# A 16-bit read of the weight words on VectorE, later residuals, and a first MLP staggered by half a chunk

**Profiler page.** One profiled execution on the slowest core, in us unless ns is written; L12 is line 12 of the kernel. 1 busy time (PEld: TensorE's weight loads), 2 busy tenths in 40 slices (PEclk: granted clock), 3 DMA queues, 4 the chain that ended last, 5 costly groups with the idle time before them and its releaser, 6 DMA issues.

```text
span 859.1 us, 14664 instructions
## 1 busy us (share of the span) xinstructions
PE 808.1 (94%) x4864; PEld 421.8 (49%) x4870; DVE 637.7 (74%) x1488; ACT 525.2 (61%) x1082; POOL 202.0 (24%) x276
## 2 busy tenths in 40 slices
PE   5987899899898899999999999999999999989997
PEld 3544664677576544344333433333333423257776
DVE  6786498755745889798987988999888884056563
ACT  4655345475563444566644776665666777957675
POOL 3799458710541133021000000000000000012120
PEclk9999999999899999899987999999999999999999
DMA  6201310200045111301011000000000000000000
GB/s 193 66 13 56 115 65 0 66 2 2 1 121 142 42 40 47 74 15 34 16 39 31 7 10 15 2 14 16 1 2 1 2 1 2 2 1 3 26 2 25
DMA packets 20318, 28.14 MB, mean 33 GB/s; under 512 B 3805, under 2 KB 14557, under 8 KB 19809
## 3 DMA queue, kind: packets, MB, share of 16 engines
q1 hardware_dynamic: 18338, 26.74, 10.6%
q10 hardware_dynamic: 872, 0.16, 0.1%
q0 software_dynamic: 1024, 0.13, 0.1%
HBM read 19.80 MB, written 4.21 MB: 28 GB/s over the span
## 4 chain that ended last, share of the span: by engine, by line
PE 74%; DVE 10%; POOL 8%; issue 3%; DMA 2%; ACT 1%; POOLq 0%; ACTq 0%; SPq 0%; DVEq 0%
PE psum L1745 17%; PE psum L1856 16%; PE psum L1839 15%; PE psum L1818 14%; PE psum L1593 2%; DVE xn L1291 2%; PE psum L1841 2%; PE psum L1802 2%; DVE mpart L1515 2%; PE psum L1820 2%; POOL normed L957 2%; DVE fg L1480 1%; POOL half L945 1%; POOL X L948 1%; POOL rest L937 1%
## 5 line engine op out<-in xcount | busy, mean ns | idle before, releaser
L1227 ACT ACTIVATE prob<-psum 128x512 f32<-128x512 f32 (+3 forms) x640 | 298.0, 562 | 158.1 <-PE psum L1839 87.8
L1515 DVE TENSOR_REDUCE mpart<-psum 128x1 f32<-128x512 f32 (+3 forms) x640 | 350.0, 602 | 51.0 <-PE psum L1818 25.2
L1856 PE MATMUL psum<-prob,vaug 128*9 128x512 f32 (+3 forms) x1280 | 151.2, 539 | 0.0
L1745 PE MATMUL psum<-hidH,fw 128*128 128x512 f32 x288 | 117.8, 409 | 4.4 <-issue 3.9
L1745 PE MATMUL psum<-hidL,fw 128*128 128x512 f32 x288 | 114.8, 399 | 0.0
L1490 DVE TENSOR_TENSOR hidL<-fg,hidH 128x512 fp32r<-128x512 f32 x64 | 44.4, 696 | 60.9 <-ACT hidH L1188 60.9
L1818 PE MATMUL psum<-ks_early,qs_early 72*128 72x512 bf16 (+1 forms) x224 | 79.7, 377 | 5.7 <-DVE mpart L1515 2.9
L1839 PE MATMUL psum<-qs_early,ks_early 74*128 74x512 bf16 (+3 forms) x224 | 81.4, 379 | 1.5 <-ACT prob L1227 1.0
L1818 PE MATMUL psum<-ks_early,qs_late 72*128 72x512 bf16 (+1 forms) x224 | 79.1, 358 | 2.3 <-DMA qs_late<-part_rows 1.2
L1839 PE MATMUL psum<-qs_late,ks_early 74*128 74x512 bf16 (+3 forms) x224 | 71.6, 358 | 0.3
L1593 PE MATMUL psum<-mw,XT 128*128 128x512 f32 x128 | 66.7, 603 | 0.4
(11 more groups left out here) (189 smaller groups left out, 1267.8 us busy)
## 6 DMA issues: line engine op xcount, KB each, us to landing
fraw<-in_mlp_w SPq DMA_DIRECT2D x11, 256.0 KB, 2.8
fw<-fraw SPq DMA_DIRECT2D x11, 256.0 KB, 2.3
qs_early<-part_rows SPq DMA_DIRECT2D x24, 96.0 KB
ks_early<-part_rows SPq DMA_DIRECT2D x6, 384.0 KB
qs_late<-part_rows SPq DMA_DIRECT2D x24, 96.0 KB
ks_late<-part_rows SPq DMA_DIRECT2D x6, 384.0 KB
rope<-in_rope SPq DMA_DIRECT2D x8, 256.0 KB, 3.7
part_rows<-qparts SPq DMA_DIRECT2D x12, 128.0 KB, 3.2
```

The lines of the kernel that those rows point to most:

```text
L1227: e.activation(prob[:, slot, lo:CH], psum[:, b, lo:CH], ACT.Exp, scale=SCALE).then_inc(read[b], 1)
L1515: e.tensor_reduce(mpart[:, s % 2, hh, t, k:k + 1], psum[:, b, 0:n], AX.X, ALU.max).then_inc(read[b], 1)
L1745: m = e.matmul(psum[:, b, :], wt, act, start=i == 0, stop=i == n - 1)
L1856: i = e.matmul(psum[32 * hh:32 * hh + DK + 1, b, lo:CH], vaug[:, k, G * g + hh, :], prob[:, slot, lo:CH], start=k == 0, stop=last, skip_gr ...
```

**Old kernel.**

- profiled execution, its own time: 860.88 us
- its span: 859.1 us
- PE busy: 808.1 us (94%)
- DVE busy: 637.7 us (74%)
- ACT busy: 525.2 us (61%)
- POOL busy: 202.0 us (24%)
- moment of barrier 0 (MLP 1 starts): about 158.4 us
- moment of barrier 1 (its maxima row ends): about 278 us
- chain that ended last: PE 74%, DVE 10%, POOL 8%

**Task.**

```python
x = x + 0.5 * moe(norm(x))        # 8 experts of 128x128, top-1, gate = largest probability
x = x + ssm(norm(x))              # inside it the input is normalized a second time, and its residual is the once normalized x
x = x + 0.5 * moe(norm(x))        # same weights
x = x + 0.5 * mlp(norm(x))
x = x + attn(norm(x))             # 16 heads of 8, causal
x = x + 0.5 * mlp(norm(x))        # same weights

def mlp(x):                       # weights are -1, 0 or 1, with a scale per output
    h = silu(x @ w1.T * s1) * (x @ w2.T * s2)      # 128 -> 512
    h = gelu(h @ h1.T * t1)                        # 512 -> 512
    h = gelu(h @ h2.T * t2)                        # 512 -> 512
    return h @ w3.T * s3                           # 512 -> 128
```

**Change tried.** Three things are changed. The weights are no longer rounded and subtracted: they are copied by a DMA to another place in DRAM, loaded from there straight into `fw` in two halves, and DVE takes the maximum over the low 16 bits of each word (11 instructions, after the "bscale" stage of the last chunk); ACT's, POOL's and the reloading DMAs' share of the check is gone, and with it `fraw` and `lowdiff`. The "residual" stages of all four chunks come after the "aggr" stage of the last chunk on POOL. In the first MLP the chunks start one after the other: the GLU of chunk c+1 goes between the hidden layers of chunk c, and the last two stages of chunk c between those of chunk c+1.

```diff
     if stage == "residual":
-        return [(GPS, 4300, [(DVE, ("apply", "inner", *a))])]
+        return [(GPS, 4300, [(DVE, ("apply", "inner", *a)), (GPS, ("aggr", "outer", NC - 1))])]
...
     if stage == "lowpart":
-        n, = a
-        return [(SPQ, 450, [("in", "mlp")] + ([(SPQ, ("reload", n - 2))] if n >= 2 else []), 3000), (SCA, 630, [(SPQ, key)]),
-                (GPS, 1300, [(SCA, key)] + ([(DVE, ("lowpart", n - 2))] if n >= 2 else [])), (DVE, 700, [(GPS, key)])]
+        return [(DVE, 600, [("in", "mlp"), (DVE, ("bscale", NC - 1))])]
...
+    def staggered(steps, beside):
+        def part(c, n, side):
+            for _ in range(n):
+                plan.run(next(steps[c]))
+                if side:
+                    next(beside, None)
+                    next(beside, None)
+
+        part(0, HB, False)
+        for c in range(NC):
+            if 2 <= c + 1 < NC:
+                part(c + 1, MLP_IN, False)
+            for n in range(2 * HB):
+                part(c, 1, c > 0)
+                if n == 1 and c:
+                    part(c - 1, 2, c > 1)
+                if c + 1 < NC and HB // 2 <= n < 3 * HB // 2:
+                    part(c + 1, 1, False)
+        part(NC - 1, 2, True)
+        for _ in beside:
+            pass
...
-    mlps(mlp, begin(), 2)
+    staggered(mlp, begin())
     plan.barrier(1)
...
+            e.dma_start(weight_rows, dram["mlp_w"]).then_inc(sem["fw_rows"], 16)
+            e.wait_ge(sem["fw_rows"], 16)
+            for w in (slice(0, NFW // 2), slice(NFW // 2, NFW)):
+                e.dma_start(fw[:, w].bitcast(F32), weight_rows[:, w]).then_inc(sem["fw_in"], 16)
...
             def lowpart(n):
-                e.wait_ge(sem["lowdiff"], n + 1)
-                e.tensor_reduce(lowmax[:, n:n + 1], lowdiff[:, n % 2, :], AX.X, ALU.max, apply_absolute_value=True).then_inc(sem["lowred"], 1)
+                e.wait_ge(sem["fw_in"], 32)
+                words = fw[:, CH * n:CH * (n + 1)].bitcast(mybir.dt.uint16)
+                e.tensor_reduce(lowmax[:, n:n + 1], words[:, 0:2 * CH:2], AX.X, ALU.max).then_inc(sem["lowred"], 1)
```

More of the change, by code:

```diff
@@ L77 @@
 FILL, FILL_GAP = 220, 800
-LANDING = {"x0": 3.8, "x1": 6.8, "x2": 9.5, "x3": 10.5, "first": 4.3, "experts": 8.5, "rows": 5, "params": 14, "cols": 4.5, "ssm": 17, "mlp": 23}
+LANDING = {"x0": 3.8, "x1": 6.8, "x2": 9.5, "x3": 10.5, "first": 4.3, "experts": 8.5, "rows": 5, "params": 14, "cols": 4.5, "ssm": 17, "mlp": 45}
 class Plan:
@@ L297, in stage_jobs @@
         return [(PE, 950, powers), (SCA, 500, [(PE, key)], 0, [key + (0,)])]
-    if stage == "reload":
-        return [(SPQ, 450, [(GPS, ("lowpart", *a))], 2500)]
     if stage == "lowpart":
-        n, = a
-        return [(SPQ, 450, [("in", "mlp")] + ([(SPQ, ("reload", n - 2))] if n >= 2 else []), 3000), (SCA, 630, [(SPQ, key)]),
-                (GPS, 1300, [(SCA, key)] + ([(DVE, ("lowpart", n - 2))] if n >= 2 else [])), (DVE, 700, [(GPS, key)])]
+        return [(DVE, 600, [("in", "mlp"), (DVE, ("bscale", NC - 1))])]
     simple = {"decay_exp": lambda: [(SCA, 2200, [("in", "params")]), (DVE, 200, [(SCA, key)])],
@@ L356, in late_jobs @@
             i = plan.glu_place[key]
-            return [(PE, 1000, [(DVE, ("enter", layer, c)), *[(SPQ, ("reload", n)) for n in range(NFC)], *ring]),
+            return [(PE, 1000, [(DVE, ("enter", layer, c)), ("in", "mlp"), *ring]),
                     (SCA, 640, [(PE, key)] + ([(DVE, plan.glu_place[i - 2])] if i >= 2 else [])),
@@ L485, in check_steps @@
 def check_steps():
-    steps = [[("lowpart", (n,), ()), ("reload", (n,), ())] for n in range(NFC)]
+    steps = [[("lowpart", (n,), ())] for n in range(NFC)]
     return steps + [[("lowmax", (), (ANY,))], [("lowflag", (), ())]]
@@ L662, in build @@
     part_rows = nc.dram_tensor("part_rows", [NC, 2, PARTS, DK, NH, CH], BF16, kind="Internal").ap()
+    weight_rows = nc.dram_tensor("weight_rows", [P, NFW], F32, kind="Internal").ap()
     scratch = nc.dram_tensor("kernel_rows", [S, 2 * P], F32, kind="Internal").ap()
@@ L670, in build @@
         read = [ctx.enter_context(nc.semaphore(f"read{b}")) for b in range(8)]
-        signals = ("x_in0 x_in1 x_in2 x_in3 ld_first ld_experts ld_rows ld_params ld_cols ld_idx ld_steps ld_bias ld_ssm ld_att ld_raw0 ld_raw1 fw_in0 fw_in1 k_out k_in ld_mix diag "
+        signals = ("x_in0 x_in1 x_in2 x_in3 ld_first ld_experts ld_rows ld_params ld_cols ld_idx ld_steps ld_bias ld_ssm ld_att fw_rows fw_in k_out k_in ld_mix diag "
                    "k_ones0 k_ones1 k_ones2 k_ones3 rope0 rope1 krows0 krows1 krows2 krows3 kparts0 kparts1 kparts2 kparts3 "
@@ L675, in build @@
                    "krow_clear bias_clear xsum hsum rest1 rests halves moe normed residual ebias ebias_sub decay_exp dt_exp dt_clip rate_exp rates loga_exp neg_decay "
-                   "loga_scaled clipped loga powers decays carry0 carry tanh_z zs scan y2 rounded lowdiff lowred lowtop lowall "
+                   "loga_scaled clipped loga powers decays carry0 carry tanh_z zs scan y2 lowred lowtop lowall "
                    "scales scales1 in_high tanh keep_high keep_low keepv gelu_high hid_low down rope_sum part0 rest0 part1 parts ones_v "
@@ L715, in build @@
         mirror = sb("mirror", [P, P])
-        lowdiff = sb("lowdiff", [P, 2, CH])
-        fraw = sb("fraw", [P, 2, CH])
         mw = sb("mw", [P, E * D])
@@ L858, in skew @@
                 e.dma_start(toep[:], skewed).then_inc(sem["k_in"], 16)
[L860 to L865, removed]
-                e.wait_ge(sem["lowdiff"], n + 1)
-                e.dma_start(fw[:, CH * n:CH * (n + 1)].bitcast(F32), fraw[:, n % 2, :]).then_inc(sem[f"fw_in{n % 2}"], 16)
             def rope_load(c):
@@ L912, in out_store @@
                 e.dma_start(yout[:, tile_rows(c), :], X[:, tile_rows(c), :]).then_inc(sem["y_out"], 16)
-            does = {"skew": skew, "lowpart": raw_in, "reload": reload, "rope": rope_load, "ones": ones, "rsplit": rsplit, "loadk": loadk, "loadq": loadq, "out": out_store}
+            does = {"skew": skew, "rope": rope_load, "ones": ones, "rsplit": rsplit, "loadk": loadk, "loadq": loadq, "out": out_store}
             for stage, *args in plan.engines[SPQ]:
@@ L966, in skewed_carry @@
                 e.memset(carry[:, :, 0:1], 0.0).then_inc(sem["carry"], 1)
[L968 to L973, removed]
             def phase(n):
@@ L1006, in rows_out @@
                     e.dma_start(qs[s % QS][KR + r:KR + r + 1, :, :], mrow[G * r:G * (r + 1), s % 2, :]).then_inc(sem[f"mrows{s % QS}"], 16)
-            does = {"aggr": aggr, "mix": mix, "sum": total, "residual": residual, "skew": skewed_carry, "lowpart": lowpart,
+            does = {"aggr": aggr, "mix": mix, "sum": total, "residual": residual, "skew": skewed_carry,
                     "phase": phase, "keep": keep, "rsum": rsum, "rest": rest_of, "rsplit": rsplit, "rows": rows_out}
@@ L1133, in spread_out @@
                 e.activation(by_state[:].rearrange("p n t -> p (n t)"), psum[:, b, 0:NT * S], ACT.Copy).then_inc(read[b], 1)
-            def rounding(n):
-                e.wait_ge(sem[f"ld_raw{n % 2}"], 16 * (n // 2 + 1))
-                e.activation(fw[:, CH * n:CH * (n + 1)], fraw[:, n % 2, :], ACT.Copy).then_inc(sem["rounded"], 1)
             def phase(n):
@@ L1238, in _ @@
                     "decay_exp": decay_exp, "step_exp": step_exp, "rate_clip": rate_clip, "powers": two_powers, "decays": decays,
-                    "krow": krow_out, "conv_in": conv_in, "reverse": reverse, "state": state, "conv_out": conv_out, "tokens": tokens_out, "spread": spread_out, "lowpart": rounding, "phase": phase,
+                    "krow": krow_out, "conv_in": conv_in, "reverse": reverse, "state": state, "conv_out": conv_out, "tokens": tokens_out, "spread": spread_out, "phase": phase,
                     "enter": enter, "glu": glu, "keep": keep, "keepv": keepv, "hid": hid, "down": down, "xcopy": xcopy, "rsum": rsum,
@@ L1445, in phase @@
                 if n == 0:
-                    e.wait_ge(sem["fw_in0"], 16 * ((NFC + 1) // 2))
-                    e.wait_ge(sem["fw_in1"], 16 * (NFC // 2))
+                    e.wait_ge(sem["fw_in"], 32)
                 e.drain().then_inc(sem["phase"], 1)
```

**After the run.** Run time went down by 1.6%.

The changed kernel took 840.77 us (median of five runs, 839.59 to 847.36), against 857.24 us for the kernel before in the same comparison: a ratio of 0.9839, with a 95% interval of 0.9806 to 0.9872. The forecast was 838 us with a range of 829 to 849. In a second comparison, made beside two other kernels, the same kernel took 844.74 us against 856.27, a ratio of 0.9882 (0.9841 to 0.9923). The two intervals overlap.

A forecast was written before the change was run, and what follows sets the result against it. Up to barrier 0 the prediction took POOL, not TensorE, as the bound; in the first MLP TensorE waits for DVE's GLUs. Gains of 9 + 2 + 1.5 + 7 = 19.5 us gave about 838 us, range 829 to 849.

The forecast's parts named there:

- 12.5 ahead of barrier 0: Stretch before the first MLP: 9 us from POOL's relief, 2 from the Ysb copy, 1.5 in the second MoE.
- POOL as the bound, and 9 us for taking residuals and a subtraction of the old weight check off it: Ahead of the last chunk's rstd: POOL limits; moving residuals and dropping one subtraction frees 13 us at most, counted as 9.
- DVE would be the next limit: Same stretch: DVE, busy for 72% of it, becomes the limit, so 9 us are counted of 13 at most.
- 2 us from Ysb's copy no longer waiting behind a weight rounding on ACT: In the SSM: ACT's Ysb copy stands behind a rounding that waited 3.49 us for weights; without it some 2 us go.
- the new reductions fit DVE's gaps around the SSM: Around the SSM: the eleven DVE reductions fit into DVE's gaps; no time of their own was counted.
- The reductions cost the same as before: Weight check on DVE: the eleven reductions stay as many and about as long.
- 1.5 us in the second MoE: Second MoE: a nearly full POOL loses two subtractions of 1.3 us, worth 1.5 us.
- The terms were treated as a plain sum: Whole kernel: the gains 9, 2, 1.5 and 7 us were added to 19.5.
- 7 us from the stagger of the first MLP: First MLP: only chunk 0's GLU stands alone, others hide under hidden layers; 7 us net.
- 4 us at the start: Start of the first MLP: TensorE waits for one chunk's GLU instead of a pair's; 4 us gained.
- 7 in the second pair: Second pair of chunks in the first MLP: their GLUs hide under hidden layers; 7 us gained.
- less 4 for uncovered changes of layer: End of the first MLP: changes of layer within a single last chunk, which nothing covers well, cost 4 us.

**Why the total was right, and where two of its terms were wrong.**

**The main cause.** The kernel got 16.5 us faster (857.24 to 840.77 us), mainly because the stretch ahead of the first MLP, in which GpSimd (POOL) was the busiest engine, lost the work that held it back: barrier 0 came at 147.4 us in place of 158.5, which is 11.1 of these 16.5 us. With the weight check and the late residuals alone, and the first MLP in its old pairs, the barrier came at 146.9 us and the kernel took 844.8 us against 858.07; next to the whole change on one chip it took 845.89 against 844.74. The medians leave about 1 us for the stagger.

**How much of the total is luck.** The forecast was 19.5 us: 12.5 ahead of barrier 0 and 7 in the first MLP. The traces show 11.1 and 0.9, so 12.0. The 4.5 us that the medians have beyond that come from no term; the five runs of the changed kernel spread from 839.59 to 847.36 us, with a mean granted clock from 0.990 to 0.979, and in the second comparison the same kernel was 11.5 us faster than before, not 16.5. That 840.77 is so near to 838 is thus partly luck; that it lay inside 829 to 849 is not, since the front alone leads to 844.8 us.

**POOL as the bound, and 9 us for taking residuals and a subtraction of the old weight check off it.** Right. The last chunk's 1/sqrt(variance) came at 70.57 us in place of 80.93, 10.4 earlier. The three residuals that had stood ahead of it (for the last of them 3.1 us for four `normed` instructions and 1.3 for the addition) went behind it and nobody waited for them: the last ended at 91.3 us, before the first SSM output was added at 95.08. That DVE would be the next limit also came true: from 50 to 70 us it is busy for 17.78 of 20 us and POOL for 16.84, and the last rstd now waited 1.74 us for DVE.

The Trainium skill, page "GPSIMD Engine Reference", section "Performance versus the Vector engine", says that an elementwise addition of two float32 tensors takes 1.96 times as long on POOL as on DVE. The trace comes near it: the same subtraction of 128x512 float32 (`hidL`, which the program gives to both engines) took 1.29 us on POOL and 0.69 us on DVE, 1.9 times as long.

**2 us from Ysb's copy no longer waiting behind a weight rounding on ACT.** (Ysb is a result of the SSM that ACT copies out of PSUM.) The mechanism was right: the copy followed its product by 0.07 us. But the stretch from the last rstd to the first SSM output did not shrink; it grew from 23.9 to 24.5 us. Two new queues ate the 2 us. The last chunk's transposes stood behind four products of the SSM kernel's rows on TensorE, probably since the front had become faster and these had not (start, duration, engine and line):

```profile
72.53 1.11 DVE L1293 TENSOR_SCALAR xn<-X,meanvar,rstd 128x128 f32<-128x128 f32 x4
73.70 1.88 PE L1626 MATMUL psum<-powers,meanw 128*1 128x512 f32 x4
...
75.51 0.66 PE L1576 MATMUL psum<-ident,xn 128*128 128x128 f32 x4
```

The normalized tile was ready at 73.64 us, its transpose began at 75.51. And the SSM's scan waited from 84.70 to 86.18 us behind seven of the eleven new reductions, of which 0.4 us reached TensorE. That the new reductions fit DVE's gaps around the SSM, as the forecast had it, was therefore not quite so. With the check alone, residuals still early, the stretch was 22.8 us, 1.1 less than before.

**The reductions cost the same as before.** Right: 0.67 us each, over the low 16 bits of each word as over the float32 words. The Trainium skill, page "VectorE: DVE Perf Modes", section "The perf-mode tier table (the rule you actually need)", gives `tensor_reduce` one speed only, whatever the type; by that rule, the trace agrees (670 ns for uint16, 675 ns for float32).

**1.5 us in the second MoE.** Measured 1.3 (53.6 to 52.3 us).

**The terms were treated as a plain sum.** This did no harm to the total, but it hid the coupling. Late residuals alone moved barrier 0 by 2.9 us, although they moved the last rstd by 8.1. Of the difference 2.2 us were lost in the SSM, where DVE stood idle for 8.65 us for a subtraction of the old check that POOL did only behind the residuals, and 3.0 in the second MoE, where POOL still had subtractions to do, the last at 151.92 us. The new check alone moved the barrier by 4.0 us. Both moved it by 11.6. The prediction gave 9 of its 12.5 us to a part that, by itself, keeps a third of that at the barrier.

**7 us from the stagger of the first MLP.** This is the step that failed: 0.9 us in the traces, 1.2 us between the medians. The forecast was 4 us at the start, 7 in the second pair, less 4 for uncovered changes of layer. The second pair's wait did go: a later chunk's GLU lies under hidden layers with TensorE busy for 18.03 of 19 us. But the start lost instead of gaining. In pairs the first hidden product came 13.0 us behind the barrier, with all eight GLU products (32 matmuls) done on TensorE; staggered it came 12.1 us behind it, with six (24 matmuls) done. So 0.9 us was gained and 1.9 us of TensorE's work (8 matmuls at 0.234 us) put off. The pair had not been paying twice: the second chunk's products already lay under the first one's latency, which is DVE's.

The clock adds to this. In two of three profiles of this start (the changed kernel's two; the stagger added to the old kernel escaped) the granted clock then fell, after TensorE had been busy for 3.02 and 2.95 of 6 us, to 0.50, the 1.2 GHz level. There 14 matmuls ran at 0.427 us apart in place of 0.234, 2.7 us more. By this estimate the start cost 1.9 + 2.7 - 0.9 = 3.7 us, and since the whole first MLP got 0.9 us shorter, all that came later gained 4.6, against the forecast's 7 less 4.

The 0.9 us is one profile against one, and the first MLP in pairs took from 122.0 to 124.8 us in five profiles. What stands firmer is the clock: before the change it was 0.87, 0.78 and 0.78 in the three windows of 6 us at the start of the second pair, and the stagger moved that stretch to its own start. Where it did not fall there, with the stagger added to the old kernel, TensorE stood for 5.2 us at the first row maximum, the clock fell there, and the first MLP was just as long (123.5 us). Putting chunk 1's GLU back at the start removed both the deferred work and the low clock behind it: clock 1.00, a first MLP of 120.4 us against 123.6, and 842.62 us against 844.74, where the intervals of the times overlap.

The Trainium skill, page "TensorE: Matmul & The Clock Gate", section "What's actually happening", says that the throttled clock is the default and activity releases it, with 1.2 and 2.4 GHz as the two states. The traces agree with the two levels; they also show that the same start kept its clock at 1.00 in one profile of three, with TensorE busy for 3.29 of 6 us.

**One wait that neither scheme removes.** TensorE stood for 3.0 us at the first row maximum, with the clock at 0.72 over the 6 us that follow (236.4 to 242.4), since its order puts that product ahead of hidden layers that were ready. The load of the keys had been issued at 226.13 us and the product began at 236.43; the profile names no releaser, so that it waits for this load is read from the order of the two and was not tried. Before the change the same product waited 2.3 us.

**What stays open.** The first MLP took 122.3 and 124.8 us in two profiles of the same kernel with pairs. In the slower one the clock was 0.72 from 253.1 to 259.1 us, where the other kept 1.00; by the shares this is 1.7 of the 2.5 us, and why it fell in one only is not shown. Nor is it shown whether the start with two GLUs is truly faster over many runs, or what decides whether the lone GLU's start loses the clock. The stagger added to the old kernel gave 3.5 us (ratio 0.9935, 0.9904 to 0.9966); on top of the other two parts it gave 1.2. Only in the first of these is its worth shown to be above zero.

**What to carry to other kernels.**

Move work that feeds something late behind the last item on which everybody waits, and count its gain at the next barrier, not at that item: two changes that clear one stage were worth 2.9 and 4.0 us alone and 11.6 together at the barrier, since the engines work in a fixed order and what one change freed stood behind the work of the other. When a front becomes faster, look at what did not move with it, here a parameter product on TensorE and a block of reductions on DVE, since it now stands in the way. Before staggering two chunks, see whether the second already hides under the first one's latency; if it does, a single chunk at the start has nearly the same latency (12.1 us against 13.0 here) and less work to fill it, and TensorE's clock may fall on top, as in two of three profiles here.

**What the runs showed of the hardware that was not expected.**

The same program part, the lone GLU at the start with TensorE busy for about half of the last 6 us, was followed by a granted clock of 0.50 in two profiles and of 1.00 in one. The copy of the 2.9 MB of weights from DRAM to DRAM landed in 12.4 us and the two halves from there to SBUF in 8.3 us (median), far ahead of their first reader; neither shows in any wait.
